# Edge stage of a graph kernel: where the layers of a small network stand among the edge weights

## Chip, cores and metric

The kernel runs on one core of a Trainium2 chip. The metric is the device time of one execution in microseconds (us). One execution more was taken with the hardware profiler; the times of instructions below are from that one.

## What is computed

Four blocks follow one another on a table x of 1250 nodes with 512 values: a segment mean, a mixture of eight experts, a message passing over 40,000 edges, and a second mixture of experts. Each takes the layer norm of x and adds its result to x. The third block is the one that the change touches. For each edge it computes

```
h = edge_attr_8                                    # 8 values of an edge
for W in (W_mlp1, W_mlp2, W_mlp3):                 # 8x64, 64x64, 64x64
    h = 1.679 * silu(h @ W / sqrt(rows of W))
w1, w2, w3, w4 = split(h @ W_mlp4 / 8, 4)          # 4 x 128 edge weights
s0, s1 = x0[sender], x1[sender]                    # gathered rows, 128 and 128x3
p1, p2 = w1*s0*y0, (w2*s0)[:, :, None]*y1          # y0, y1: edge_attr_4
p3, p4 = w3[:, :, None]*s1*y0, w4*(s1 . y1)/sqrt(3)
out    = segment_sum([p1, p4], [p2, p3], receiver) @ W_out
```

## The kernel before

The edges are sorted by receiver and packed into 352 tiles of 128 edges. Four tiles make a step, so the edge stage is a loop over 88 steps, s = 0 to 87. The engines run their own copies of that loop, each in the order written in its function, and meet through counters on which an instruction waits.

In step s TensorE (PE, function `tensor`) does this, in this order. `weights_of` (L1741) multiplies the network's last hidden values by W_mlp4, once for the first pair of the step's tiles and once for the second; each pair has two of four PSUM banks, and each call waits until VectorE has used up that pair's banks of the step before. Then come the layers of the small network that are due (`mlp_product`), for later edges. Then `sum_up(s - 1)` adds the messages of the step before into two PSUM banks (first L1758, then L1761).

VectorE (DVE) makes the messages: `messages_of` takes for each pair one instruction of L1044 and two of L1049, which read the weights in PSUM and the gathered rows. After a step it makes half of the next step's selection matrices (L1032, and once in four steps L1021).

ScalarE (ACT, function `scalar`) does for step s, in this order: the activations of the layers that PE did in step s (`mlp_function`: L1332, L1334 and L1336 for layers 1, 2 and 3), `carry(s - 1)`, which for each of the two sum banks copies it out (L1403) and scales it in place (L1406), waiting for each half of `sum_up`, and then `picks_of(s + 1)`, eight small instructions (L1391) for the other half of the selection matrices.

GpSimd (POOL) issues one gather of 128 sender rows per tile (L1953), which waits until the tile eight places earlier is done.

The small network works on batches of eight tiles, that is two steps, and is spread over steps. Layer 0 is a transpose on PE (L1690) with a copy on ACT (L1330); layers 1 (L1696), 2 and 3 (both L1703) are products on PE with a silu on ACT. Its order is written out in `mlp_order`: in an even step layer 1 of batch r + 1 and layer 3 of batch r, in an odd step layer 2 of batch r + 1 and, every second time, layer 0 of two batches (r = s // 2 + 1). The layers of one place in this list are issued together behind the second pair of weights; PE counts one `p_prod` for the place, on which ACT waits, and before a place PE waits on `a_mlp`, the count of activations done, for all the layers of all places ahead of it (`mlp_ahead`). Layers 1 and 2 write the same columns of PSUM, layer 3 others; layer 3 reads `act2`, which the silu of layer 2 wrote a step earlier, and the silu of layer 1 writes `act1`.

PE's products of no use (`spin`, L1473) stand at the first step and at the last.

Of the kernel before, what the change touches and what calls it, by code (L numbers as in the profile page):

```python
# [41 lines left out]
Q = 4  # L42
BT = 8
NTILE = -(-((NE - NW) // TILE + NW) // BT) * BT
STEPS = NTILE // Q
SUMS = 2
NB = NTILE // BT
# [94 lines left out]
def mlp_order():  # L142


    first = [[(0, 0)], [(0, 1)], [(0, 2)], [(1, 1), (0, 3)], [(1, 2), (2, 0)]]
    gaps = []
    for s in range(STEPS):
        r = s // 2 + 1
        gap = [(r + 1, 1), (r, 3)] if s % 2 == 0 else [(r + 1, 2)] + ([(r + 2, 0)] if r % 2 == 0 else [])
        gaps.append([x for x in gap if x[0] < NB])  # L150
    order = [x for g in first + gaps for x in g]
    before = itertools.accumulate([len(g) for g in first + gaps], initial=0)
    ahead = {x: n for n, g in zip(before, first + gaps) for x in g}
    done = {x: n + 1 for n, g in enumerate(first + gaps) for x in g}
    return first, gaps, ahead, {x: n for n, x in enumerate(order)}, done


def program(nc, consts, x, anc, sub, leaf_table, src, dst, ea4, ea8, gate, w13, w2, w_up, w_mlp1, w_mlp23,
            w_mlp4, w_out, ew, ei, v1, v2, out):
    ctx = ExitStack()  # L160
    with ctx:

        def sem(name):
            return ctx.enter_context(nc.semaphore(name))
# [39 lines left out]
        ident, ones, before = K["ident"], K["ones"], K["before"]  # L204
# [51 lines left out]
        gap, least = find(LEAVES), find(LEAVES)  # L256
# [21 lines left out]
        top1, top2, first, gap2 = small(NT), small(NT), small(NT), small(NT)  # L278
# [19 lines left out]
        xT, hT, part = ([t.rearrange("p (s c) -> p s c", s=2) for t in ts] for ts in ((xT0, xT1), (hT0, hT1), part))  # L298
# [100 lines left out]
        a_pick, a_mlp = sem("last_picks_made"), sem("mlp_activated")  # L399
        a_sum, a_kept = sem("sums_copied"), sem("sums_kept")  # L400
        p_prod, p_tp, p_sum = sem("mlp_product"), sem("edge_weights"), sem("step_summed")
# [8 lines left out]
        mlp_first, mlp_gaps, mlp_ahead, mlp_place, mlp_done = mlp_order()  # L410
# [748 lines left out]
        def scalar(a):  # L1159
# [63 lines left out]
            for k in range(NG):  # L1223
                if k >= 4:
                    a.wait_ge(p_start, k - 3)
                for c in range(4):
                    done = a.activation(out=diag[k % 4][:, c], in_=ident[:EP, :EP], func=ACT.Identity,
                                        scale=start_part[:, c % 2 * NW + 2 * k + c // 2:c % 2 * NW + 2 * k + c // 2 + 1])
# [97 lines left out]
            def mlp_function(r, layer):  # L1326
                b = mlp_out[layer]
                a.wait_ge(p_prod, mlp_done[r, layer])
                if layer == 0:
                    a.activation(out=fT, in_=b, func=ACT.Copy).then_inc(a_mlp, 1)  # L1330
                elif layer == 1:
                    a.activation(out=act1.rearrange("p (h x) -> p h x", h=2), in_=b, func=ACT.Silu, scale=8 ** -0.5).then_inc(a_mlp, 1)  # L1332
                elif layer == 2:
                    a.activation(out=act2.rearrange("p (h x) -> p h x", h=2), in_=b, func=ACT.Silu, scale=SILU_2MOM / 8).then_inc(a_mlp, 1)  # L1334
                else:
                    a.activation(out=act3[r % 2].rearrange("p (h x) -> p h x", h=2), in_=b, func=ACT.Silu,  # L1336
                                 scale=SILU_2MOM / 8).then_inc(a_mlp, 1)
# [70 lines left out]

            picks_of(0)
            for s in range(STEPS + 1):  # L1410
                for r, layer in mlp_gaps[s] if s < STEPS else []:
                    mlp_function(r, layer)
                if s:
                    carry(s - 1)
                if s + 1 < STEPS:
                    picks_of(s + 1)
# [18 lines left out]
            for u in range(NT + 1):  # L1435
# [5 lines left out]
                for h in range(2):  # L1441
                    done = a.activation(out=sums_T[u % 2][:, h * 512:(h + 1) * 512], in_=banks[2 * (u % 2) + h][:, :],
                                        func=ACT.Copy)
# [25 lines left out]
        def tensor(pe):  # L1469
# [6 lines left out]
            for t in range(NT):  # L1476
                mm = pe.matmul(out=banks[2][:, t:t + 1], lhsT=in_sub[:, t * NP:(t + 1) * NP].bitcast(F32), rhs=K["sub512"],
                               start=True, stop=True)
# [32 lines left out]
            for t in range(NT):  # L1511
                g = slice(t % Q * WN, t % Q * WN + WN)
                pe.wait_ge(a_ln, t + 1)
                mm = pe.matmul(out=banks[0][g, :], lhsT=in_bound[:, t * WN:(t + 1) * WN], rhs=ln[:, t], start=t < Q,
                               stop=t + Q >= NT, skip_group_check=True)
# [23 lines left out]
            for t in range(NT):  # L1539
# [3 lines left out]
                for k in range(4):  # L1543
                    mm = pe.matmul(out=banks[2][:, t * E0:(t + 1) * E0], lhsT=lnT[:, k, t * NP:(t + 1) * NP],
                                   rhs=gate_sb[:, k], start=k == 0, stop=k == 3)
# [13 lines left out]
            for k in range(NG):  # L1559
                pe.wait_ge(a_diag, k + 1)  # L1560
                for c in range(4):
                    mm = pe.matmul(out=banks[3 + c // 2][:EP, 0:EJ], lhsT=diag[k % 4][:, c], rhs=marks[:, k],
                                   start=k + c % 2 == 0, stop=k == NG - 1 and c % 2 == 1)
# [123 lines left out]
            def mlp_product(r, layer):  # L1687
                b = mlp_out[layer]
                if layer == 0:
                    mm = pe.transpose(out=b, in_=feat[:, r * 64:(r + 2) * 64], identity=ident)  # L1690
                elif layer == 1:
                    for k in range(2):
                        q = r % 2 * 2 + k
                        for h in range(2):
                            p = slice(64 * h, 64 * (h + 1))
                            mm = pe.matmul(out=b[:, h, k * 128:(k + 1) * 128], lhsT=m1_sb[p, q * 128:(q + 1) * 128],  # L1696
                                           rhs=fT[p], start=True, stop=True, skip_group_check=True)
                else:
                    w, given = (m23_sb[:, 0:HID], act1) if layer == 2 else (m23_sb[:, HID:2 * HID], act2)
                    for k in range(2):  # L1700
                        for h in range(2):
                            p = slice(64 * h, 64 * (h + 1))
                            mm = pe.matmul(out=b[64 * k:64 * (k + 1), h], lhsT=w[p],  # L1703
                                           rhs=given[p, k * 256:(k + 1) * 256], start=True, stop=True,
                                           skip_group_check=True)
                return mm
# [5 lines left out]
            for t in range(NT):  # L1712
                s = t % 2
# [5 lines left out]
                for k in range(4):  # L1719
                    mm = pe.matmul(out=banks[2 + s][:, k * 128:(k + 1) * 128], lhsT=nT[s][:, k * 128:(k + 1) * 128],  # L1720
                                   rhs=wup_sb[:, 0:MUL] if k == 0 else wup_sb[:, MUL:2 * MUL], start=True, stop=True)
                mm.then_inc(p_up, 1)
            pe.wait_ge(g_packed, 4)
            for place in mlp_first:
                if mlp_ahead[place[0]]:
                    pe.wait_ge(a_mlp, mlp_ahead[place[0]])
                for r, layer in place:
                    mm = mlp_product(r, layer)
# [3 lines left out]
            def weights_of(i):  # L1732

                batch, k = i // BT, (i % BT) // 2
                if i % BT == 0:
                    pe.wait_ge(a_mlp, mlp_place[batch, 3] + 1)
                if i >= Q:
                    pe.wait_ge(v_msg, i - Q + 2)
                for h in range(2):
                    p = slice(64 * h, 64 * (h + 1))  # L1740
                    mm = pe.matmul(out=tp_bank[(i + h) % Q], lhsT=act3[batch % 2][p, k * 128:(k + 1) * 128], rhs=m4_sb[p],  # L1741
                                   start=True, stop=True)
                mm.then_inc(p_tp, 1)
# [24 lines left out]
            pe.wait_ge(*rows_made(NT - 1))  # L1768
            for s in range(STEPS + 1):
                if s < STEPS:  # L1770
                    for i in range(s * Q, (s + 1) * Q, 2):
                        weights_of(i)
                    if mlp_gaps[s]:
                        pe.wait_ge(a_mlp, mlp_ahead[mlp_gaps[s][0]])
                        for r, layer in mlp_gaps[s]:
                            mm = mlp_product(r, layer)
                        mm.then_inc(p_prod, 1)
                if s == 0:
                    spin(3, banks[0])
                if s == STEPS:  # L1780
                    spin(3, banks[6])
                if s:
                    sum_up(s - 1)
                if s == 0:
                    spin(4, banks[0])
# [41 lines left out]
            for t in range(NT):  # L1827
# [10 lines left out]
                for extra in extra_hl:  # L1838
                    mm = pe.matmul(out=bank[:, :], lhsT=extra_hot[t], rhs=extra, start=False, stop=True,
                                   skip_group_check=True)  # L1840
# [7 lines left out]
            for e in range(E1):  # L1848
                pe.wait_ge(v_w1, e + 1)
                for h in range(2):  # L1850
                    if e:
                        pe.wait_ge(a_gelu, 2 * (e - 1) + h + 1)
                    for k in range(4):
                        for a, b in PASSES:
                            mm = pe.matmul(out=banks[2 + h][:, :], lhsT=a1_hl[:, a, k, h * 128:(h + 1) * 128],  # L1855
                                           rhs=x_hl[:, b, k], start=k + a + b == 0, stop=k == 3 and a == 1)
                    mm.then_inc(p_h, 1)
                pe.wait_ge(v_w2, e + 1)
                for k in range(2):
                    pe.wait_ge(v_h, 2 * e + k + 1)  # L1860
                    for t in range(T5):
                        n = e * T5 + t
                        if e and k == 0:
                            pe.wait_ge(v_y, n - T5 + 1)
                        for a, b in PASSES:
                            mm = pe.matmul(out=banks[4 + n % 4][:, :], lhsT=h_hl[k][:, a, t * NP:(t + 1) * NP],  # L1866
                                           rhs=a2_hl[:, b, k], start=k + a + b == 0, stop=k == 1 and a == 1)
# [347 lines left out]
```

## Time and profile before

| | us |
|---|---|
| runs | 1439.96, 1442.81, 1446.02; median 1442.81 |
| profiled execution | 1439.01 |
| its span, first to last instruction | 1437.0 |
| PE busy in the span | 1354.1 (94%) |
| DVE busy | 1160.9 (81%) |
| ACT busy | 1004.7 (70%) |
| POOL busy | 917.8 (64%) |

The span lies within the profiled execution; 2 us stand around it. The busy times are sums over all stages, which differ in what limits them. The edge stage runs from about 837 to 1300 us of the span. Matmuls are pipelined and the ends of their records are modelled, so the starts are the surer numbers; PEld is PE's loading of weights ahead of the products. In a timeline row the first number is the start in us, the second how long the group lasted, "xN" the number of instructions merged in it, and a bracket the time that the engine stood idle before it with what ended that.

### The profile page before, as it was taken

To read this page: it belongs to the slowest core of one execution; us is meant where nothing else is said; L and a number is where in the kernel's file an instruction comes from. 1 tells how busy PE (TensorE), PEld (TensorE's weight loads), DVE (VectorE), ACT (ScalarE), POOL (GpSimd) and SP (SyncE) were. 2 spreads that over 40 slices of the span, in tenths; PEclk is the share of its full clock that TensorE was granted. 3 is DMA by queue.
4 is the path that set the end of the run, shared out by engine and by line. 5 is a ranking of instruction groups with operands and counts; after the bars stand their busy time and mean duration, and the time that the engine had idled before them with its cause. 6 is when DMAs were issued, how large, how long until landed. Compare 5 with 4: busy or idle time off the path is not lost.

```text
span 1437.0 us, 24654 instructions
## 1 busy us (share of the span) xinstructions
PE 1354.1 (94%) x8774; PEld 830.7 (58%) x8774; DVE 1160.9 (81%) x1635; ACT 1004.7 (70%) x2000; POOL 917.8 (64%) x762
## 2 busy tenths in 40 slices
PE   4957999999899999999999699999999999998998
PEld 3545747887278865888567544334333443337887
DVE  6888928997189963999379679999999999994665
ACT  6337727887188854888366479999999999884443
POOL 4226676888888888878883477777776777662000
PEclk9959999999999999999999899999999999999999
DMA  9429476369737766674613679999999989994321
GB/s 340 156 105 320 127 269 222 85 218 329 242 60 256 241 223 199 226 268 129 203 20 75 223 241 304 300 298 301 304 301 296 303 301 299 290 299 154 139 89 59
DMA packets 91603, 316.56 MB, mean 220 GB/s; under 512 B 23754, under 2 KB 25988, under 8 KB 80859
## 3 DMA queue, kind: packets, MB, share of 16 engines
q1 hardware_dynamic: 45832, 202.57, 37.8%
q0 software_dynamic: 45648, 112.41, 29.0%
q8 instruction: 70, 1.15, 0.3%
q14 instruction: 53, 0.43, 0.1%
HBM read 378.96 MB, written 77.16 MB: 317 GB/s over the span
## 4 chain that ended last, share of the span: by engine, by line
PE 65%; DVE 18%; DMA 7%; POOL 4%; issue 4%; ACT 2%; SPq 0%; DVEq 0%; POOLq 0%; ACTq 0%
PE pair L1599 32%; DVE arena L1049 8%; PE pair L1636 5%; PE pair L1741 5%; DMA arena<-node_table,arena 3%; PE pair L1855 3%; PE pair L1866 3%; DVE arena L1044 3%; PE pair L1653 3%; PE pair L1761 3%; POOL arena L1953 3%; PE pair L1590 2%; PE pair L1758 2%; POOL pair_rows L1906 1%; PE pair L1807 1%
## 5 line engine op out<-in xcount | busy, mean ns | idle before, releaser
L1916 POOL DMA_INDIRECT sorted_edges<-arena x311 | 460.7, 1481 | 105.6 <-issue 97.8
L910 DVE TENSOR_TENSOR weights_hl<-arena,weights_hl 128x1024 fp32r<-128x1024 f32 x342 | 405.3, 1223 | 62.1 <-ACT weights_hl L1242 59.2
L1953 POOL DMA_INDIRECT arena<-node_table,arena x352 | 337.4, 958 | 134.2 <-issue 79.5
L1242 ACT ACTIVATE weights_hl<-arena 128x1024 fp32r<-128x1024 f32 x342 | 351.8, 1059 | 46.4 <-PE pair L1599 46.2
L1599 PE MATMUL pair<-weights_hl,rows_hl 128*128 128x512 f32 x1368 | 326.0, 395 | 4.2 <-ACT weights_hl L1242 3.0
L1049 DVE TENSOR_TENSOR arena<-pair,arena 128x768 f32<-128x768 f32 x352 | 318.9, 947 | 0.0
L1599 PEld LDWEIGHTS pair<-weights_hl,rows_hl 128*128 128x128 f32 x1368 | 251.8, 188 | 69.8 <-DVE weights_hl L910 10.4
L1741 PE MATMUL pair<-arena 64*128 64x512 f32 x704 | 189.5, 637 | 4.9 <-DVE arena L1049 3.0
L1599 PE MATMUL pair<-weights_hl,hidden_hl 128*128 128x512 f32 x684 | 165.8, 396 | 0.0
L1391 ACT ACTIVATE arena<-arena 128x32 f32<-128x32 bf16 x704 | 157.8, 314 | 0.0
L1599 PEld LDWEIGHTS pair<-weights_hl,hidden_hl 128*128 128x128 f32 x684 | 125.0, 188 | 25.6
L1044 DVE TENSOR_TENSOR arena<-pair,arena 128x512 f32<-128x512 f32 x176 | 120.4, 684 | 20.5 <-PE pair L1741 18.8
L1761 PE MATMUL pair<-arena 128*32 128x256 f32 x2112 | 130.1, 379 | 0.0
L1403 ACT ACTIVATE arena<-pair 128x512 f32<-128x512 f32 x176 | 105.2, 598 | 30.9 <-PE pair L1758 22.6
L929 DVE TENSOR_TENSOR arena<-pair,arena 128x512 f32<-128x512 f32 x69 | 47.3, 686 | 97.9 <-ACT arena L1280 70.0
L1761 PEld LDWEIGHTS pair<-arena 128*32 128x32 f32 x2112 | 68.6, 110 | 82.9 <-issue 52.7
L1741 PEld LDWEIGHTS pair<-arena 64*128 64x128 f32 x704 | 55.2, 186 | 102.7 <-DVE arena L1049 70.7
L1406 ACT ACTIVATE pair<-pair,arena 128x512 f32<-128x512 f32 x174 | 114.5, 658 | 0.0
L1280 ACT ACTIVATE arena<-pair 128x512 f32<-128x512 f32 x69 | 41.4, 600 | 97.7 <-PE pair L1636 83.9
L1758 PE MATMUL pair<-arena 128*32 128x512 f32 x704 | 93.8, 604 | 0.0
L1636 PE MATMUL pair<-arena 128*64 128x512 f32 x352 | 87.0, 602 | 0.5 <-DMA arena<-in_w 0.5
L1926 POOL DMA_INDIRECT node_sums<-arena x27 | 50.1, 1854 | 47.5 <-ACT arena L1288 33.0
(292 smaller groups left out, 1537.0 us busy)
## 6 DMA issues: line engine op xcount, KB each, us to landing
arena<-in_w SPq DMA_DIRECT2D x73, 2048.0 KB, 8.5
arena<-in_w SPq DMA_DIRECT2D x85, 1024.0 KB, 8.9
sums<-arena SPq DMA_DIRECT2D x88, 512.0 KB, 5.6
other_down<-in_w SPq DMA_DIRECT2D x8, 1024.0 KB, 11.7
arena<-in_v SPq DMA_DIRECT2D x16, 512.0 KB, 4.8
pair_rows<-arena SPq DMA_DIRECT2D x1, 5934.0 KB, 26.2
arena<-pair_rows SPq DMA_DIRECT2D x23, 256.0 KB, 4.0
arena<-node_table,arena POOLq DMA_INDIRECT x352, 5.3
```

Source lines behind the costliest of these rows:

```text
L910: v.tensor_tensor(out=part[s][:, 1], in0=by_chunk(n)[4], in1=part[s][:, 0].bitcast(F32), op=ALU.subtract).then_inc(v_low, 1)
L1044: v.tensor_tensor(out=m[:, :, 0:2], in0=tp[:, :].rearrange("p (t w u) -> p t w u", t=2, w=4)[:, :, 0:2], in1=rows_in[:, :, 0:1].to_broadca ...
L1049: v.tensor_tensor(out=m[:, t, 2:8].rearrange("p (w m) u -> p w m u", w=2), in0=w34.unsqueeze(2).to_broadcast([128, 2, 3, MUL]), in1=rows_i ...
L1242: a.activation(out=part[s][:, 0], in_=cols, func=ACT.Copy).then_inc(a_high, 1)
L1391: done = a.activation(out=picks[s % NPICK][:, j, c], in_=hot[s // HOT_STEPS % NHOT][:, s % HOT_STEPS, j], func=ACT.Copy, scale=recs[:, j * ...
L1599: mm = pe.matmul(out=bank[:, :], lhsT=st[:, a], rhs=part[s][:, w, half * 512:(half + 1) * 512], start=begins and (a, w) == (0, 0), stop=en ...
L1636: mm = pe.matmul(out=banks[2 + 2 * s + c][HALF * h:HALF * (h + 1), :], lhsT=xS[:, at:at + HALF], rhs=w[:, c], start=k == 0, stop=k == 3, s ...
L1741: mm = pe.matmul(out=tp_bank[(i + h) % Q], lhsT=act3[batch % 2][p, k * 128:(k + 1) * 128], rhs=m4_sb[p], start=True, stop=True)
L1758: mm = pe.matmul(out=bank, lhsT=pick, rhs=m[:, 1:5], start=s == 0, stop=True, skip_group_check=True)
L1761: mm = pe.matmul(out=bank.rearrange("p (b u) -> p b u", b=4)[:, c - 1:4:4 - c], lhsT=pick, rhs=m[:, 0:c + 5:c + 4], start=s == 0 and c == ...
L1916: g.indirect_dma_start(out=sorted_edges, out_offset=bass.IndirectOffsetOnAxis(ap=slot_i[:, j:j + 1], axis=0), in_=er[:, j, :], in_offset=N ...
L1953: g.indirect_dma_start(out=row, out_offset=None, in_=table, in_offset=bass.IndirectOffsetOnAxis(ap=senders[:, i:i + 1], axis=0)).then_inc( ...
```

## The change

In an even step the two layers get a place each: layer 1 of batch r + 1 is issued between the two pairs of weights, layer 3 of batch r behind the second pair. In an odd step layers 2 and 0 stay where they were. Each place has a wait on `a_mlp` ahead of it and a `p_prod` behind it, so an even step now has two of both. `mlp_ahead` is counted over the new places: layer 3's wait counts all that stands before it in the list, layer 1 of the same step among it. ACT's order of activations is the old one.

```
@@ mlp_order
-        gap = [(r + 1, 1), (r, 3)] if s % 2 == 0 else [(r + 1, 2)] + ([(r + 2, 0)] if r % 2 == 0 else [])
-        gaps.append([x for x in gap if x[0] < NB])
-    order = [x for g in first + gaps for x in g]
-    before = itertools.accumulate([len(g) for g in first + gaps], initial=0)
-    ahead = {x: n for n, g in zip(before, first + gaps) for x in g}
-    done = {x: n + 1 for n, g in enumerate(first + gaps) for x in g}
+        gap = [[(r + 1, 1)], [(r, 3)]] if s % 2 == 0 else [[], [(r + 1, 2)] + ([(r + 2, 0)] if r % 2 == 0 else [])]
+        gaps.append([[x for x in part if x[0] < NB] for part in gap])
+    places = first + [part for gap in gaps for part in gap if part]
+    order = [x for g in places for x in g]
+    before = itertools.accumulate([len(g) for g in places], initial=0)
+    ahead = {x: n for n, g in zip(before, places) for x in g}
+    done = {x: n + 1 for n, g in enumerate(places) for x in g}
@@ scalar
-                for r, layer in mlp_gaps[s] if s < STEPS else []:
+                for r, layer in mlp_gaps[s][0] + mlp_gaps[s][1] if s < STEPS else []:
                     mlp_function(r, layer)
@@ tensor
-                    for i in range(s * Q, (s + 1) * Q, 2):
-                        weights_of(i)
-                    if mlp_gaps[s]:
-                        pe.wait_ge(a_mlp, mlp_ahead[mlp_gaps[s][0]])
-                        for r, layer in mlp_gaps[s]:
-                            mm = mlp_product(r, layer)
-                        mm.then_inc(p_prod, 1)
+                    for h in range(2):
+                        weights_of(s * Q + 2 * h)
+                        if mlp_gaps[s][h]:
+                            pe.wait_ge(a_mlp, mlp_ahead[mlp_gaps[s][h][0]])
+                            for r, layer in mlp_gaps[s][h]:
+                                mm = mlp_product(r, layer)
+                            mm.then_inc(p_prod, 1)
```

## Rows read from the trace of the kernel before

**Rows 1.** Chain of work that ended last: shares of the span by engine.

```profile
PE 65%; DVE 18%; DMA 7%; POOL 4%; issue 4%; ACT 2%; SPq 0%; DVEq 0%; POOLq 0%; ACTq 0%
```

**Rows 2.** Stretch table: length, busy PE, PEld, DVE, ACT, POOL, clock, DMA share, GB/s.

```profile
900.00:940.00 40.00, 39.85 (x394) 15.92 (x386) 39.29 (x56) 36.84 (x107) 29.32 (x31) 1.00 0.91 298
```

**Rows 3.** Timeline of PE over four steps, odd, even, odd, even, odd.

```profile
1018.84 1.06 PE L1758 MATMUL pair<-arena 128*32 128x512 f32 x8
...
1021.13 2.15 PE L1741 MATMUL pair<-arena 64*128 64x512 f32 x8
1023.11 0.61 PE L1696 MATMUL pair<-arena 64*128 64x128 f32 x8
1023.65 0.66 PE L1703 MATMUL pair<-arena 64*64 64x256 f32 x8
1024.24 1.06 PE L1758 MATMUL pair<-arena 128*32 128x512 f32 x8
...
1026.54 2.33 PE L1741 MATMUL pair<-arena 64*128 64x512 f32 x8
1028.80 0.66 PE L1703 MATMUL pair<-arena 64*64 64x256 f32 x8
1029.39 1.07 PE L1758 MATMUL pair<-arena 128*32 128x512 f32 x8
...
1037.12 1.99 PE L1741 MATMUL pair<-arena 64*128 64x512 f32 x8
1039.03 0.66 PE L1703 MATMUL pair<-arena 64*64 64x256 f32 x8
1039.63 0.33 PE L1690 MATMUL pair<-arena 128*128 128x128 f32 x1
1039.88 1.06 PE L1758 MATMUL pair<-arena 128*32 128x512 f32 x8
```

**Rows 4.** Timeline of ACT in the same stretch.

```profile
1020.03 0.60 ACT L1403 ACTIVATE arena<-pair 128x512 f32<-128x512 f32 x1 [0.32 <-PE pair L1758]
...
1022.33 1.79 ACT L1391 ACTIVATE arena<-arena 128x32 f32<-128x32 bf16 x8
1024.38 0.60 ACT L1332 ACTIVATE arena<-pair 128x512 f32<-128x512 f32 x1 [0.26 <-PE pair L1703]
...
1038.32 1.80 ACT L1391 ACTIVATE arena<-arena 128x32 f32<-128x32 bf16 x8
1040.01 0.58 ACT L1334 ACTIVATE arena<-pair 128x512 f32<-128x512 f32 x1
```

**Rows 5.** Timelines of DVE over one step, and of POOL, one gather.

```profile
1038.39 0.69 DVE L1044 TENSOR_TENSOR arena<-pair,arena 128x512 f32<-128x512 f32 x1 [0.36 <-PE pair L1741]
...
1040.73 0.68 DVE L1044 TENSOR_TENSOR arena<-pair,arena 128x512 f32<-128x512 f32 x1
...
1043.06 0.41 DVE L1032 TENSOR_TENSOR arena<-arena 128x256 f32<-128x256 bf16 x1
...
1012.54 0.96 POOL L1953 DMA_INDIRECT arena<-node_table,arena  x1 [0.30 <-issue]
```

**Rows 6.** Timelines ahead of the stage, ACT then PE: silu, product that waits for it.

```profile
821.16 0.60 ACT L1332 ACTIVATE arena<-pair 128x512 f32<-128x512 f32 x1
...
821.81 0.66 PE L1703 MATMUL pair<-arena 64*64 64x256 f32 x8 [1.19 <-ACT arena L1332]
```

**Rows 7.** Timeline of PE: first and last sums of the steady stretch, steps 2 and 82.

```profile
845.36 1.07 PE L1758 MATMUL pair<-arena 128*32 128x512 f32 x8
...
1267.25 1.06 PE L1758 MATMUL pair<-arena 128*32 128x512 f32 x8
```

**Rows 8.** Stretch table, columns as in rows 2, and one PE timeline row at step 0.

```profile
825.50:828.00 2.50, 2.29 (x11) 0.99 (x13) 0.00 (x0) 0.88 (x4) 1.89 (x3) 0.50 0.69 200
...
1284.00:1290.00 6.00, 4.74 (x46) 1.78 (x44) 5.67 (x9) 4.18 (x14) 2.89 (x4) 1.00 0.98 309
...
827.17 2.84 PE L1741 MATMUL pair<-arena 64*128 64x512 f32 x8
```

## Prediction, made before the changed kernel was run

> **What bounds the kernel now.** I read the chain of waits first, for which engine's work ends last over the whole span: TensorE has 65% of it, VectorE 18% [rows 1]. The change lies in the edge stage alone, so I turned to the table of stretches. In 40 us of that stage PE is busy for 39.85, DVE for 39.29 (98.2%), ACT for 36.84 (92%), at a granted clock of 1.00 [rows 2]. Three engines are nearly full there, and the reader should take from it that any new wait of one will be felt, since the others have hardly any slack to lend.
>
> Then the timelines of one period. The loop repeats after four steps, from one odd step with a transpose to the next: 1018.84 to 1039.88, 21.04 us [rows 3]. I cut it at the start of the first sums, L1758, and call that moment X. PE's parts, start to start with nothing between them, are: sums 2.29 (1018.84 to 1021.13), both pairs of weights 1.91 (1037.12 to 1039.03), so 0.96 for one, layer 1 0.54 (1023.11 to 1023.65), layer 2 or 3 0.59 (1023.65 to 1024.24), the transpose 0.25 (1039.63 to 1039.88) [rows 3]. An even step of PE's own work is 2.29 + 1.91 + 0.54 + 0.59 = 5.33, an odd one 4.79 or, with the transpose, 5.04. Four steps make 20.49, so PE is held for 0.55 in 21.04. The hold shows as weights that last longer than 1.91: 1.98 in the even step at 1021.13, 2.26 in the odd step at 1026.54 [rows 3]; there the second pair waits for DVE to free its banks. DVE has 98.2% of 21.04 = 20.67 of work per period. So PE and DVE bound the stage together, each within 3% of the period.
>
> ACT comes third, but its order matters. It starts its carry at X + 1.19 (1018.84 to 1020.03, ended by PE's L1758), its picks 2.30 after that (1020.03 to 1022.33), and behind the picks stands the silu of layer 1 at 1024.38, which today waits 0.26 for PE [rows 3, 4]. So ACT is not waited for today: PE needs the silu of a step only one step later.
>
> **The change, part by part.** Nothing is added to any engine's work but 42 counter increments on PE and 42 waits; no DMA is issued, moved or passed, and the gathers' issue stays on its own queue. Steps 0, 2, ... 82 have both layers, 42 steps; in step 84 only layer 3 is left.
>
> *Layer 1 moved ahead of the second pair.* It delays that pair by 0.54. Behind it DVE waits for the second pair's weights, but DVE is then on the first pair's messages, 2.34 long (1038.39 to 1040.73), which cannot begin until 1.27 after the first pair began (1037.12 to 1038.39) [rows 3, 5]. The second pair's weights begin 0.96 + 0.54 = 1.50 after the first pair and are ready 1.27 later, at 2.77, while DVE asks for them at 1.27 + 2.34 = 3.61. I cost it at nothing; without that cover it would be 0.54 in each even step, 42 x 0.54 = 23 us.
>
> Its own wait for ACT asks for the layers of the step before, whose silu starts right behind the picks: the one at 1040.01 [rows 4], 0.13 after that step's X of 1039.88 [rows 3], so it is done by 0.9 after X, a copy for layer 0 with it, and layer 1 comes at X + 2.29 + 0.96 = 3.25. Nothing.
>
> *Filling PE's hold.* If the second pair waits for DVE in an even step, layer 1 now runs inside that wait. What is to be won is what the even steps lose: 1.98 - 1.91 = 0.07 here. At most it is all of the 0.55 per period, 21 x 0.55 = 11.6 us.
>
> *The split place: layer 3's wait.* Before, both layers stood in one place and waited for the places ahead. Now layer 1 is a place of its own, ahead of layer 3's, so layer 3's wait counts the silu of layer 1 of the same step, although layer 3 reads only `act2`. ACT makes that silu behind the carry and the picks. From X: carry 1.19, picks 2.30 later at 3.49 [rows 3, 4]. The picks hold ACT for 1.69 until the next instruction starts, taken where that instruction did not wait (1038.32 to 1040.01) [rows 4], so silu 1 starts at 5.18 and lasts 0.60: 5.78. From the end of a silu to the product that waited for it is 0.05 (821.16 + 0.60 = 821.76, product at 821.81) [rows 6]: 5.83. PE gets there at 2.29 + 1.91 + 0.54 = 4.74, so it stands for 1.09. Layer 3 takes 0.59, and the next sums start at X + 6.42 where today they start at 5.40 (1018.84 to 1024.24) [rows 3].
>
> Queued behind the wait on PE are layer 3, the sums, and the next step's first pair of weights, for which DVE waits. ACT can't help itself either: its next carry waits for those sums. So the stall closes a loop, sums, carry, picks, silu 1, layer 3, sums, and no engine can run ahead through it.
>
> What is given back: DVE is now early. In the even step it ends its messages at about X + 2.29 + 1.27 + 2 x 2.34 = 8.24, and the following odd step's second pair is wanted at 6.42 + 2.29 + 0.96 = 9.67, so PE's hold in the odd steps goes. These become 4.79 and 5.04, and ACT is in time for them: its carry, picks and silu 2 end at X + 5.78 against the next carry at 4.79 + 1.19 = 5.98. POOL needs 4 x 1.26 = 5.04 per step (0.96 + 0.30) [rows 5], below the new mean of 5.67.
>
> *Sum.* A new period is 2 x 6.42 + 4.79 + 5.04 = 22.67 against 21.04. From step 2's sums to step 82's there are 20 periods in 421.89 us (845.36 to 1267.25) [rows 7], 21.09 each. They become 20 x 22.67 = 453.4, +31.5. One even step more (step 2 itself) pays about 1.0. Step 0 pays nothing: PE's spins cover what ACT is late. At the end DVE, a little earlier against the sums than today, may give back up to 1. Together +32 us: 1439.0 + 32 = 1471 for an execution like the profiled one, which lies 4 below the median of the runs shown; on the median 1442.8 + 32 = 1475, and I say 1474.
>
> Bounds. The silu's hand-over has one kind of row, 0.05; below it 0. If the picks hold ACT for their whole 1.79, each even step is 0.10 longer, +4. If the odd steps keep today's 5.15 (1024.24 to 1029.39), each second odd step keeps 0.36, 21 x 0.36 = +8. Without any hand-over it is 41 x 0.05 = 2 less. That gives +30 to +44; with the runs' own spread of 3 either way, 1470 to 1490. Below that the range reaches to 1462, since a chain of six terms that is 0.2 too long in a place I have no row for would make 8 less.
>
> *The clock.* PE's new stand of 1.09 comes once in 11.3 us, and PE stays busy for 20.49 of 22.67 (90%). In the stretch 1284 to 1290 PE was busy for 4.74 of 6.00 (79%), with waits for DVE, and the granted clock was 1.00, the 2.4 GHz level [rows 8]. So I keep the clock.
>
> The Trainium skill, page "TensorE: Matmul & The Clock Gate", section "A second HAM failure mode: psum-queue depth-cycling", speaks against such a change: short idle times that recur between groups of matmuls, as PE cycles through PSUM banks, made the clock swing between its two levels and cost throughput. By that rule the clock would fall here too; by the row of 1284 to 1290 it does not. The time that such a fall gives is the last rival.
>
> **The rivals.** *Faster: the wait is over before PE comes.* Then layer 1 only fills PE's hold, 21 x 0.07 to 0.55 = 1.5 to 11.6 us less: 1431 to 1441. This decides where silu 1 ends before X + 4.69, that is 1.09 earlier than my chain gives. For it speaks that ACT is idle for 8% [rows 2]; against it, that this idle time lies behind the picks, in the waits for PE at 1020.03 and 1024.38 [rows 4], and none between carry and picks. 5 in 100.
>
> *No change: the stall falls into time that PE loses anyway.* PE's hold is 0.55 per period; two stalls are 2.18. The hold can swallow a quarter of it, as the sum has it. For more DVE would need spare weights: with DVE already waiting 0.36 for PE at 1038.39 [rows 5], it has none. 1443, 5 in 100.
>
> *The clock falls with the stall.* At 825.5 to 828 the clock was 0.50, the 1.2 GHz level, after PE had waited for ACT between products (1.19 before 821.81 [rows 6]), and eight products of the weights took 2.84 there against 1.99 [rows 3, 8]. One such stretch in each even step adds 0.85, 42 x 0.85 = 36: 1510. Against it stands the 1284 row. 4 in 100.
>
> **How the numbers follow.** The forecast has 86 in 100, its own range 1470 to 1490. The range of 1462 to 1490 leaves out the other three cases, 14, and a few of its own. Faster by over 0.5% (7 us, about what a measurement of this kernel can tell from no change): 5 in 100. Within: 5. Slower: 86 + 4 = 90.
>
> **What would show it.** Right: in even steps L1703 released by ACT's L1332 after about 1.1 us, L1696 between two groups of four L1741; L1332 no longer waiting for PE, starting right behind L1391; periods of about 22.7; DVE waiting about 1.3 us per even step for L1741, its share falling to 91%; odd steps' L1741 groups at 1.99 throughout; clock 1.00. Wrong: no wait of L1703 on ACT, or one well under 1 us, since then picks or carry end earlier than my chain has it; or odd steps that stay at 5.15, which would put the result at the upper end.

## The result and the profile after

The changed kernel took 1473.47 us (median of 8 runs, 1469.38 to 1477.50) against 1440.51 (8 runs) of the kernel before: ratio 1.0222, 95% interval 1.0202 to 1.0243, 33 us slower. Its profiled span is 1470.6 us. Lines of the changed kernel lie one further down: the weights are L1742, layer 1 L1697 and on ACT L1333, layers 2 and 3 L1704 and on ACT L1335 and L1337, the sums L1759 and L1762, carry L1404 and L1407, picks L1392, the messages L1045 and L1050.

The chain of waits by engine now reads

```profile
PE 75%; ACT 11%; DVE 6%; DMA 4%; issue 2%; POOL 2%; SPq 0%; DVEq 0%; POOLq 0%; ACTq 0%
```

ACT came from 2% to 11%, DVE went from 18% to 6% [rows 1]. These are shares of the whole span. Followed over 1000 to 1100 us alone, which lie in the edge stage, the chain of the changed kernel has 30% on ACT (L1392 15.3%, L1404 5.4%, L1407 5.0%, L1333 4.4%) and nothing on DVE: the loop that sets the pace there now runs through ACT. The table of stretches, columns as in [rows 2], has for the same 40 us of the edge stage

```profile
900.00:940.00 40.00, 35.63 (x369) 14.64 (x366) 37.27 (x53) 34.15 (x98) 27.35 (x29) 1.00 0.88 281
```

All engines do less in 40 us than before, and none of them is full: DVE, the busiest, has 37.27 of 40. The clock is 1.00, the 2.4 GHz level, as before. What they wait for stands in the list of waits from 850 to 1300 us (us in total, times, longest):

```profile
PE pair L1704 <- ACT arena L1333: 42.6, 39, 1.1
DVE arena L1045 <- PE pair L1742: 38.5, 40, 1.1
```

PE waits 39 times for the silu of layer 1, once in every even step of that stretch, and DVE, one link on, 40 times for PE. One even and one odd step of PE, from the sums of an odd step:

```profile
1047.17 1.07 PE L1759 MATMUL pair<-arena 128*32 128x512 f32 x8
1048.05 1.48 PE L1762 MATMUL pair<-arena 128*32 128x256 f32 x24
1049.46 1.13 PE L1742 MATMUL pair<-arena 64*128 64x512 f32 x4
1050.42 0.61 PE L1697 MATMUL pair<-arena 64*128 64x128 f32 x8
1050.87 1.03 PE L1742 MATMUL pair<-arena 64*128 64x512 f32 x4
1052.98 0.66 PE L1704 MATMUL pair<-arena 64*64 64x256 f32 x8 [1.09 <-ACT arena L1333]
1053.58 1.06 PE L1759 MATMUL pair<-arena 128*32 128x512 f32 x8
1054.46 1.48 PE L1762 MATMUL pair<-arena 128*32 128x256 f32 x24
1055.87 1.99 PE L1742 MATMUL pair<-arena 64*128 64x512 f32 x8
1057.78 0.66 PE L1704 MATMUL pair<-arena 64*64 64x256 f32 x8
1058.38 0.33 PE L1691 MATMUL pair<-arena 128*128 128x128 f32 x1
1058.63 1.06 PE L1759 MATMUL pair<-arena 128*32 128x512 f32 x8
```

The even step lasts 6.41 (1047.17 to 1053.58) against 5.40 [rows 3]. ACT in the same step:

```profile
1048.36 0.60 ACT L1404 ACTIVATE arena<-pair 128x512 f32<-128x512 f32 x1 [0.23 <-PE pair L1759]
...
1050.66 1.79 ACT L1392 ACTIVATE arena<-arena 128x32 f32<-128x32 bf16 x8
1052.35 0.58 ACT L1333 ACTIVATE arena<-pair 128x512 f32<-128x512 f32 x1
1053.71 0.60 ACT L1337 ACTIVATE arena<-pair 128x512 f32<-128x512 f32 x1 [0.78 <-PE pair L1704]
```

Layer 1's product was finished by about 1051; its silu starts at 1052.35, when the picks let it. It does not wait for PE any more [rows 4]; now ACT waits 0.78 for layer 3. DVE has its gap after the even step, 0.80 in one and 1.14 in the next:

```profile
1045.93 0.69 DVE L1045 TENSOR_TENSOR arena<-pair,arena 128x512 f32<-128x512 f32 x1 [0.80 <-PE pair L1742]
...
1057.14 0.69 DVE L1045 TENSOR_TENSOR arena<-pair,arena 128x512 f32<-128x512 f32 x1 [1.14 <-PE pair L1742]
```

The sums of step 2 and of step 82 answer to [rows 7]:

```profile
849.46 1.06 PE L1759 MATMUL pair<-arena 128*32 128x512 f32 x8
...
1303.04 1.07 PE L1759 MATMUL pair<-arena 128*32 128x512 f32 x8
```

That is 453.58 for twenty periods, 22.68 each, against 421.89: +31.7 us, nearly all of the loss of 33.

### The profile page after: what moved, and what is told of

It reads as the page before. It is cut to its first block, busy times and chain, and to the rows that moved or that the text cites. A ratio compares the mean times of both kernels' runs of the same rounds, so it can differ in the third digit from the quotient of the medians.

```text
span 1470.6 us, 24654 instructions
## 1 busy us (share of the span) xinstructions
PE 1346.4 (92%) x8774; PEld 830.0 (56%) x8774; DVE 1162.2 (79%) x1635; ACT 1003.6 (68%) x2000; POOL 915.8 (62%) x762
## 3 DMA queue, kind: packets, MB, share of 16 engines
q8 instruction: 70, 1.15, 0.3%
## 4 chain that ended last, share of the span: by engine, by line
PE 75%; ACT 11%; DVE 6%; DMA 4%; issue 2%; POOL 2%; SPq 0%; DVEq 0%; POOLq 0%; ACTq 0%
PE pair L1600 32%; PE pair L1762 8%; PE pair L1742 6%; PE pair L1759 6%; ACT arena L1392 5%; PE pair L1637 5%; PE pair L1704 4%; PE pair L1856 3%; PE pair L1867 3%; PE pair L1654 3%; PE pair L1591 2%; ACT arena L1404 2%; ACT pair L1407 2%; ACT arena L1333 1%; POOL pair_rows L1907 1%
## 5 line engine op out<-in xcount | busy, mean ns | idle before, releaser
L1600 PE MATMUL pair<-weights_hl,rows_hl 128*128 128x512 f32 x1368 | 329.3, 398 | 4.1 <-ACT weights_hl L1243 3.0
L1050 DVE TENSOR_TENSOR arena<-pair,arena 128x768 f32<-128x768 f32 x352 | 318.9, 948 | 0.0
L1742 PE MATMUL pair<-arena 64*128 64x512 f32 x704 | 183.9, 619 | 1.7 <-DVE arena L1050 1.6
L1045 DVE TENSOR_TENSOR arena<-pair,arena 128x512 f32<-128x512 f32 x176 | 120.4, 684 | 51.5 <-PE pair L1742 51.0
L1392 ACT ACTIVATE arena<-arena 128x32 f32<-128x32 bf16 x704 | 157.8, 314 | 0.0
L1404 ACT ACTIVATE arena<-pair 128x512 f32<-128x512 f32 x176 | 105.2, 598 | 44.2 <-PE pair L1759 36.3
L1762 PE MATMUL pair<-arena 128*32 128x256 f32 x2112 | 130.1, 379 | 0.0
L1762 PEld LDWEIGHTS pair<-arena 128*32 128x32 f32 x2112 | 68.6, 110 | 82.9 <-issue 52.7
L1407 ACT ACTIVATE pair<-pair,arena 128x512 f32<-128x512 f32 x174 | 114.6, 658 | 0.0
L1704 PE MATMUL pair<-arena 64*64 64x256 f32 x704 | 58.8, 404 | 47.2 <-ACT arena L1333 46.0
L1759 PE MATMUL pair<-arena 128*32 128x512 f32 x704 | 93.7, 604 | 0.0
L1742 PEld LDWEIGHTS pair<-arena 64*128 64x128 f32 x704 | 57.0, 187 | 61.1 <-issue 47.9
```

Source lines behind the costliest of these rows:

```text
L1050: v.tensor_tensor(out=m[:, t, 2:8].rearrange("p (w m) u -> p w m u", w=2), in0=w34.unsqueeze(2).to_broadcast([128, 2, 3, MUL]), in1=rows_i ...
L1392: done = a.activation(out=picks[s % NPICK][:, j, c], in_=hot[s // HOT_STEPS % NHOT][:, s % HOT_STEPS, j], func=ACT.Copy, scale=recs[:, j * ...
L1407: a.activation(out=banks[b][:, :], in_=banks[b][:, :], func=ACT.Copy, scale=g_same[:, s + 1:s + 2]).then_inc(a_kept, 1)
L1600: mm = pe.matmul(out=bank[:, :], lhsT=st[:, a], rhs=part[s][:, w, half * 512:(half + 1) * 512], start=begins and (a, w) == (0, 0), stop=en ...
L1759: mm = pe.matmul(out=bank, lhsT=pick, rhs=m[:, 1:5], start=s == 0, stop=True, skip_group_check=True)
L1762: mm = pe.matmul(out=bank.rearrange("p (b u) -> p b u", b=4)[:, c - 1:4:4 - c], lhsT=pick, rhs=m[:, 0:c + 5:c + 4], start=s == 0 and c == ...
```

## Experiments

The question was whether the time goes into PE's wait for the silu (A), into the weights that layer 1 makes late (B), or into having more places in a step (C). Diffs are against the changed kernel.

**The wait without the move.** Both pairs of weights come first, as before the change, then the two places.

```
                 if s < STEPS:
+                    for i in range(s * Q, (s + 1) * Q, 2):
+                        weights_of(i)
                     for h in range(2):
-                        weights_of(s * Q + 2 * h)
                         if mlp_gaps[s][h]:
```

> Layer 1 stays behind the second pair of weights, as before the change, but layers 1 and 3 are two places, each with its wait and its count. Theory A (the time goes into PE's wait of layer 3 for the silu of layer 1, which stands behind ACT's carry and picks): PE comes to the wait at X + 4.74 as in the changed kernel, silu 1 ends at X + 5.78, so the same loss: 1470 to 1478 us. Rival B (the time goes because layer 1 ahead of the second pair makes these weights late for DVE): nothing is moved here, 1437 to 1445.

Measured 1471.70, ratio to before 1.0196 (1.0168 to 1.0225). Nothing was moved, and the loss is there. In PE's timeline layer 3 stands and waits for ACT:

```profile
1039.30 2.15 PE L1742 MATMUL pair<-arena 64*128 64x512 f32 x8
1041.28 0.61 PE L1697 MATMUL pair<-arena 64*128 64x128 f32 x8
1042.82 0.66 PE L1704 MATMUL pair<-arena 64*64 64x256 f32 x8 [0.93 <-ACT arena L1333]
```

The wait is shorter than 1.09 because PE comes to it later, its weights being held for DVE (1.98 start to start here, 2.23 in the next even step, against 1.91). The step ends at the same place: that next one lasts 6.42 (1048.22 to 1054.64). Rival B is out as the main cause. C is still in, since there are as many places here.

**The move without the stall.** The wait stays where it is in the order of the layers, and PE gets something to do ahead of it: layer 3 of an even step goes behind the sums, on ACT its silu goes behind the carry.

```
@@ tensor (mlp_place_of: the wait, the products and the count of one place)
                         weights_of(s * Q + 2 * h)
-                        if mlp_gaps[s][h]:
+                        if mlp_gaps[s][h] and not (h == 1 and s % 2 == 0):
+                            mlp_place_of(mlp_gaps[s][h])
...
                     sum_up(s - 1)
+                if s < STEPS and s % 2 == 0 and mlp_gaps[s][1]:
+                    mlp_place_of(mlp_gaps[s][1])
@@ scalar
-                for r, layer in mlp_gaps[s][0] + mlp_gaps[s][1] if s < STEPS else []:
+                for r, layer in mlp_gaps[s][0] + (mlp_gaps[s][1] if s % 2 else []) if s < STEPS else []:
                     mlp_function(r, layer)
                 if s:
                     carry(s - 1)
+                for r, layer in mlp_gaps[s][1] if s < STEPS and s % 2 == 0 else []:
+                    mlp_function(r, layer)
```

> Layer 1 stands between the pairs as in the changed kernel, and layer 3 of an even step moves behind the step's sums (on ACT its silu moves behind the carry), so that PE has 2.29 us of sums between the second pair and the wait: PE would come to it at X + 7.0, after silu 1's end at X + 5.8. Theory A: the loss is gone, 1434 to 1446 us. Rival B: layer 1 still delays the second pair, so at least 1460. Rival C (more places, waits and counts in a step cost by themselves): 1470 to 1477, since there are as many as in the changed kernel.

Measured 1438.63, ratio to before 0.9986 (0.9966 to 1.0006). With layer 1 between the pairs, with both waits and both counts, the whole loss is gone. So neither B nor C costs anything that shows; the stall is the loss. PE's timeline over an even step, with one row of the odd step behind it, up to the sums one period later (the weights are L1744 here, the layers L1699 and L1706, the sums L1761):

```profile
1039.62 1.06 PE L1761 MATMUL pair<-arena 128*32 128x512 f32 x8
1040.50 1.48 PE L1764 MATMUL pair<-arena 128*32 128x256 f32 x24
1041.91 1.13 PE L1744 MATMUL pair<-arena 64*128 64x512 f32 x4
1042.88 0.61 PE L1699 MATMUL pair<-arena 64*128 64x128 f32 x8
1043.32 1.03 PE L1744 MATMUL pair<-arena 64*128 64x512 f32 x4
1044.28 1.07 PE L1761 MATMUL pair<-arena 128*32 128x512 f32 x8
...
1048.52 1.13 PE L1744 MATMUL pair<-arena 64*128 64x512 f32 x4 [0.23 <-DVE arena L1050]
...
1060.48 1.06 PE L1761 MATMUL pair<-arena 128*32 128x512 f32 x8
```

The period is 20.86 (1039.62 to 1060.48), a little under the 21.04 of before. So it was timed once more.

> The kernel with layer 3 behind the sums once more, in five rounds, because its periods were shorter than those of the kernel before, 20.86 against 21.04 us (1039.62 to 1060.48). If the period decides, 20 x 0.18 = 3.6 us less than before, a ratio of 0.9975 (0.996 to 0.999). If something outside of the period gives it back, a ratio whose interval holds 1.000 in its middle.

Measured 1435.66 against 1439.11, ratio 0.9977 (0.9961 to 0.9993), as the period says. This version beats both kernels, by a quarter of a per cent over the one before. Where that gain comes from was not tested. PE is still held for DVE, 0.23 ahead of the second pair of an odd step in the timeline above, so the hold is not simply filled. What the traces show is that the two pairs and layer 1 of an even step take 2.37 (1041.91 to 1044.28) and not 1.91 + 0.54, and that DVE waits less for PE. In the lists of waits from 860 to 1260 us the kernel before, then this one, have

```profile
DVE arena L1044 <- PE pair L1741: 6.7, 19, 0.4
DVE arena L1045 <- PE pair L1744: 2.8, 17, 0.2
```

**ACT's order alone.** PE's order is untouched; the silu of layer 1 stands after four of the eight picks.

```
                 for j in range(PICKED, Q):
+                    if j == Q - 1 and s and mlp_gaps[s][0]:
+                        mlp_function(*mlp_gaps[s][0][0])
                     for c in range(4):
@@ the loop over s
-                for r, layer in mlp_gaps[s][0] + mlp_gaps[s][1] if s < STEPS else []:
+                for r, layer in (mlp_gaps[s][0] if s == 0 else []) + mlp_gaps[s][1] if s < STEPS else []:
```

> PE's order is that of the changed kernel; only ACT's is another: the silu of layer 1 stands in the middle of the eight picks, not behind them. Theory A: silu 1 starts about 0.85 earlier, at X + 4.35, PE's wait shrinks from 1.09 to about 0.25, an even step lasts 5.58 and a period 2 x 5.58 + 4.79 + 5.04 = 20.99, where DVE's 20.67 is near: 1437 to 1449 us. Rivals B and C: PE's order has not changed, 1470 to 1477.

Measured 1441.27, ratio 1.0002 (0.9986 to 1.0018). PE's timeline has the wait that was expected, to the hundredth:

```profile
1045.72 1.03 PE L1744 MATMUL pair<-arena 64*128 64x512 f32 x4
1047.00 0.66 PE L1706 MATMUL pair<-arena 64*64 64x256 f32 x8 [0.25 <-ACT arena L1333]
```

PE's order is that of the changed kernel, so B and C, which lie in that order, can't explain the change: the size of the stall is set by what stands ahead of the silu on ACT. Two stalls of 0.25 are 0.50 per period, and a period is 21.20 (step 2's sums at 846.35 to step 82's at 1270.43, a twentieth) against 21.09: most of what is left of the stall falls into time that PE lost to DVE anyway. The expectation had 20.99, with all of it gone.

**Half as many stalls, and half as many again.** In the first kernel every second even step keeps its layers together; in the second the layers 2 and 0 of odd steps are split in the same way as 1 and 3.

```
@@ half
+        if s % 4 == 2:
+            gap = [[], [(r + 1, 1), (r, 3)]]
@@ half as many again
-        gap = [[(r + 1, 1)], [(r, 3)]] if s % 2 == 0 else [[], [(r + 1, 2)] + ([(r + 2, 0)] if r % 2 == 0 else [])]
+        gap = [[(r + 1, 1)], [(r, 3)]] if s % 2 == 0 else [[(r + 1, 2)], [(r + 2, 0)] if r % 2 == 0 else []]
```

> Only every second even step is split, 21 of 42; the others keep layers 1 and 3 together behind the second pair. Theory A, with the 0.55 us per period that PE is held in the kernel before taken up by the stall: a period is 6.42 + 5.33 + 4.79 + 5.04 = 21.58 against 21.04, +11 us: 1449 to 1454. If the loss simply goes with the number of stalls: 1457.

> The change is carried on: in the 21 odd steps with a layer 0, that layer gets a place of its own too, behind the second pair, with layer 2 between the pairs, so that it waits for the silu of layer 2 of the same step. Theory A: silu 2 starts behind the picks at X + 5.18 and ends at 5.78, PE comes to layer 0 at X + 4.79 and waits to 5.83, so these odd steps last 6.08 against 5.04: 21 x 1.04 = +22 us on the changed kernel's 1473.5, 1495 (1488 to 1500). Rivals (a cost of the move or of places as such, or a loss that DVE's slack would hide by now): 1470 to 1482.

Measured 1457.60 (ratio 1.0107, 1.0079 to 1.0135) and 1496.11 (ratio 1.0404, 1.0376 to 1.0431). The second came within its range, with layer 0 released late by ACT:

```profile
1043.46 1.13 PE L1742 MATMUL pair<-arena 64*128 64x512 f32 x4
1045.33 0.33 PE L1691 MATMUL pair<-arena 128*128 128x128 f32 x1 [0.74 <-ACT arena L1335]
1045.59 1.06 PE L1759 MATMUL pair<-arena 128*32 128x512 f32 x8
```

The odd step with layer 0 lasts 6.07 (1039.52 to 1045.59), as expected. In part the total is luck: the odd step without layer 0, where layer 2 now stands between the pairs, lasts 5.00 (1052.00 to 1057.00) and not 4.79, a cost that the expectation did not have, and from step 2's sums to step 82's the kernel takes 24.3 more than the changed one, where twenty times 1.04 are 20.8.

The first missed its range and met the plain count of stalls. I had let the stall take up all that PE is held for. Its timeline shows that PE is still held, in the even step that is not split, where both pairs last 2.24 (1041.91 to 1044.15) and not 1.91, so a period is 21.94 (1039.62 to 1061.56) and not 21.58:

```profile
1039.62 1.07 PE L1761 MATMUL pair<-arena 128*32 128x512 f32 x8
1040.51 1.48 PE L1764 MATMUL pair<-arena 128*32 128x256 f32 x24
1041.91 2.41 PE L1744 MATMUL pair<-arena 64*128 64x512 f32 x8
1044.15 0.61 PE L1699 MATMUL pair<-arena 64*128 64x128 f32 x8
...
1061.56 1.06 PE L1761 MATMUL pair<-arena 128*32 128x512 f32 x8
```

DVE waited 0.80 for PE after the stall (at 1060.32) and comes out of it late for the next second pair. Stall and hold fall into different steps here, and they add up.

**Filling the hold without a stall.** All layers of a step stand between the pairs as one place, in both kinds of step, in odd ones alone, in even ones alone.

```
@@ both; for one kind of step alone the other keeps [[], [...]]
+        gap = [[(r + 1, 1), (r, 3)], []] if s % 2 == 0 else [[(r + 1, 2)] + ([(r + 2, 0)] if r % 2 == 0 else []), []]
```

> In both kinds of step all layers stand between the pairs as one place, with the wait for the places ahead only. Theory A: no stall, and the layers fill PE's hold ahead of the second pair (0.55 per period of 21.04); a period is then DVE's 20.67 and a little: 1431 to 1440 us. Rival B (layers ahead of the second pair make it late for DVE): slower than the kernel before by up to 0.59 in each step, 1441 to 1490.

> Even steps as in the kernel before, both layers behind the second pair; in odd steps layers 2 and 0 stand between the pairs. The hold of the kernel before sits mostly in odd steps (0.35 in one of two). Theory A: 21 x 0.35 = 7 us less, 1432 to 1439. Rival B: 1441 or more.

> Odd steps as in the kernel before; in even steps layers 1 and 3 stand together between the pairs as one place. This is the move with both layers and without the new wait. Theory A: even steps lose only 0.07 to 0.10 each to the hold, 42 x 0.08 = 3 us to be won: 1436 to 1442. Rival B: the second pair is ready 1.13 later, at 3.36 after the first pair's start where DVE asks at 3.61, so nothing, or if that cover fails up to 1460.

Measured 1441.51 (ratio 1.0011, 0.9996 to 1.0027), 1439.05 (0.9995, 0.9977 to 1.0013) and 1440.58 (1.0003, 0.9988 to 1.0018): no difference from the kernel before in any of them. The first two were expected to be faster (1431 to 1440, 1432 to 1439) and were not; the third lies in its range. So 1.13 us of layers ahead of the second pair does not make it late for DVE, as the prediction's cover had it; but with all layers between, the hold is gone and no time is won. In the both-kinds kernel PE has no gap left and its period is 21.15 (1039.32 to 1060.47):

```profile
1039.32 1.06 PE L1759 MATMUL pair<-arena 128*32 128x512 f32 x8
...
1041.61 1.13 PE L1742 MATMUL pair<-arena 64*128 64x512 f32 x4
1042.67 0.66 PE L1704 MATMUL pair<-arena 64*64 64x256 f32 x8
1043.26 0.33 PE L1691 MATMUL pair<-arena 128*128 128x128 f32 x1
1043.52 1.13 PE L1742 MATMUL pair<-arena 64*128 64x512 f32 x4
1044.58 1.06 PE L1759 MATMUL pair<-arena 128*32 128x512 f32 x8
...
1060.47 1.06 PE L1759 MATMUL pair<-arena 128*32 128x512 f32 x8
```

A pair that stands apart takes 1.06 each time (1041.61 to 1042.67, 1043.52 to 1044.58), 2.12 for two, where two in a row took 1.91 [rows 3]. Breaking the group costs 0.21 in an odd step and 0.11 in an even one, 0.64 per period with two of each; the hold that was filled was 0.55. In the other two the hold did not go but stood elsewhere: with odd steps alone, two pairs of an even step take 2.11 (1054.72 to 1056.83); with even steps alone, those of an odd step take 2.22 (1050.13 to 1052.35).

## Why the prediction was right, and where not

*The place and its price.* The forecast was 1474 in 1462 to 1490; 1473.47 came. That the two agree to half a microsecond is luck: the forecast started from 1442.8, the kernel before measured 1440.51 over more runs, and the loss was 33 where 32 was added. The mechanism is not luck. The term that carries it, layer 3's wait, was 1.09 us in an even step and was measured at 1.09. The links of its chain came as read from the rows: carry at X + 1.19 (1047.17 to 1048.36), picks 2.30 later, silu 1.69 after that, layer 3 at X + 5.81 against 5.83. PE was ready a little earlier than forecast, as the two pairs with layer 1 between them took 2.37 and not 2.45; counted by starts, as the forecast counts, it stood 1.15, and the profile's 1.09 counts from the modelled end of the weights. The new period of 22.67 was 22.68. The runs with the wait alone, with the stall covered and with ACT's order changed show that this wait is the cause.

*What is given back.* That the odd steps lose their hold is so in the changed kernel: the L1742 group of the odd step lasts 1.99, and that step took 5.05 (1053.58 to 1058.63) with its transpose. As a general term it failed: with half the stalls half the loss was left (+17 of +33), and of the 0.55 that the stall was to take up, 0.33 was still there in the even step that is not split.

*Smaller sizes.* DVE's wait was forecast at 1.3 per even step and was 0.80 and 1.14, as its own selection matrices (L1033, and once in four steps L1022) had made its messages start later: at 1050.93, X + 3.76, right behind L1033, where the chain has X + 3.56. Step 2 paid 0.75, where I said 1.0: its sums lie 4.10 later than before, and 3.35 of that was there already at step 1's sums (843.05 against 839.70), ahead of the first stall; 3.34 of it lies in front of the loop, where the change does nothing (its layer 1 at 826.53 against 823.19). At the end of the stage 0.7 was given back, of up to 1. Step 0 paid nothing, but not for the reason given: silu 1 ended at 833.60, layer 3 came at 833.75 without a wait, so there was nothing for the spins to cover.

*Layer 1 ahead of the second pair* cost nothing, as the cover says. What it could fill was small: with the stall covered, the kernel is a quarter of a per cent ahead of the one before, and how much of that is the filled hold stays open.

*A step worded wrongly.* I wrote that layer 3 waits for the silu "although layer 3 reads only `act2`", as if no more than the counting made it wait. By the code (`mlp_out`) layers 1 and 3 write different columns, but of the same two PSUM banks. A kernel in which layer 3 runs while ACT reads layer 1 out of those banks was for that reason not tried; that the wait could just be dropped is not shown. What was tried is to cover it.

The Trainium skill, page "PSUM — Partial Sum Buffer", section "PSUM bank collisions raise a hardware error ⚠️", says that a TensorE write and a ScalarE read of one bank and quadrant at the same time is an error that the hardware does not arbitrate. No run here shows it.

*The clock* stayed at 1.00, the 2.4 GHz level, from 860 to 1260 us with a stand of 1.09 in each even step, and also in the kernel with stalls in odd steps too, where PE was busy for 351 of these 400 us. The rule of the Trainium skill that the prediction weighed, page "TensorE: Matmul & The Clock Gate", section "A second HAM failure mode: psum-queue depth-cycling", would have had it swing; in this case the measurement decides against it.

## What to carry to other kernels

When a group of operations is split in two so that one half can start earlier, ask what the second half's wait now counts, and follow the waited-for instruction through its own engine's queue: here it sat behind 4 us of carry and picks, and no busy share shows that. Put work that does not need the answer between the question and the wait; moving layer 3 behind 2.3 us of sums turned +33 us into -3.

## What the runs showed of the hardware

Eight products of one shape in a row, start to start with what follows, took 1.91 us, two groups of four with layers of another shape (L1704, L1691) between them 2.12. With layer 1 between them, whose loaded weights have the same 64x128 shape, the two groups and the layer took 2.37 (1041.91 to 1044.28), 0.08 less than the 1.91 + 0.54 of before. That it is the shape that decides is an inference from these two neighbours; it was not tested by itself.
